# Three rounded products and the maximum's rows laid under one another in the contraction

**Trace summary.** The page is one execution under the profiler, slowest core; times in us unless marked ns, Lnnn a source line. Parts: engine busy times, 40 slices in busy tenths (PEclk is TensorE's granted clock), DMA queues, the critical chain, the costliest instruction groups (busy, mean ns, idle before and its releaser), DMA issues.

```text
span 414.0 us, 5583 instructions; the slowest of 8 cores (409.5 to 414.0 us)
## 1 busy us (share of the span) xinstructions
PE 396.7 (96%) x2208; PEld 297.1 (72%) x2208; DVE 222.9 (54%) x331; ACT 168.8 (41%) x227; POOL 180.0 (43%) x142
## 2 busy tenths in 40 slices
PE   7999999999999989999989899989999999999996
PEld 5888788888888778664434333679887888888884
DVE  4712936638337977367565611461186494463494
ACT  1644361371262161154356475344428326304211
POOL 3576087472272544136184242031925917504032
PEclk9999999999999998699999999999999999999999
DMA  8855025054042000000111130000640723200002
GB/s 213 265 174 188 30 94 199 17 174 130 0 152 103 0 0 2 0 2 2 51 52 52 53 102 2 2 0 2 173 131 18 211 79 106 96 2 1 0 2 101
DMA packets 9386, 30.84 MB, mean 74 GB/s; under 512 B 1040, under 2 KB 1424, under 8 KB 9360
## 3 DMA queue, kind: packets, MB, share of 16 engines
q1 hardware_dynamic: 9360, 30.48, 23.6%
HBM read 29.43 MB, written 1.05 MB: 74 GB/s over the span
## 4 chain that ended last, share of the span: by engine, by line
PE 71%; DVE 17%; ACT 5%; POOL 2%; DMA 2%; issue 2%; SPq 1%; DVEq 0%; POOLq 0%
PE banks L922 36%; PE banks L930 13%; PE banks L975 5%; PE banks L1088 5%; PE banks L1033 3%; DVE neg_max L841 3%; PE banks L984 2%; DMA stage<-weights 2%; PE banks L989 2%; DVE first L740 1%; DVE top L741 1%; PE banks L1015 1%; DVE mag L743 1%; DVE keep L762 1%; DVE h L769 1%
## 5 line engine op out<-in xcount | busy, mean ns | idle before, releaser
L527 POOL TENSOR_TENSOR w<-stage,w 128x1024 fp32r<-128x1024 f32 x26 | 64.9, 2518 | 47.1 <-ACT w L596 47.1
L922 PE MATMUL banks<-xt_hi,w 128*128 128x512 f32 (+1 forms) x304 | 83.4, 358 | 1.0 <-DVE xt_lo L724 0.9
L922 PE MATMUL banks<-xt_hi,wb 128*128 128x512 f32 x256 | 80.1, 390 | 0.9 <-DVE h L782 0.9
L782 DVE TENSOR_TENSOR h<-h,banks 128x512 f32<-128x512 f32 x32 | 21.9, 685 | 97.5 <-ACT h L629 97.5
L629 ACT ACTIVATE h<-banks 128x512 f32<-128x512 f32 x32 | 19.1, 597 | 118.8 <-PE banks L922 118.8
L922 PEld LDWEIGHTS banks<-xt_hi,w 128*128 128x128 f32 x304 | 54.4, 189 | 10.3 <-DVE xt_lo L724 1.6
L922 PEld LDWEIGHTS banks<-xt_hi,wb 128*128 128x128 f32 x256 | 48.1, 188 | 11.8 <-DVE h L782 1.7
L922 PE MATMUL banks<-xt_lo,w 128*128 128x512 f32 (+1 forms) x152 | 54.0, 356 | 0.0
L841 DVE TENSOR_REDUCE neg_max<-banks 128x2 f32<-128x1024 f32 x32 | 38.7, 1220 | 25.4 <-PE banks L975 25.3
L922 PE MATMUL banks<-xt_lo,wb 128*128 128x512 f32 x128 | 49.8, 389 | 0.0
L527 POOL TENSOR_TENSOR odd<-stage,odd 128x1024 fp32r<-128x1024 f32 x8 | 21.4, 2696 | 59.0 <-ACT odd L596 59.0
(11 more groups left out here) (112 smaller groups left out, 539.4 us busy)
## 6 DMA issues: line engine op xcount, KB each, us to landing
stage<-weights SPq DMA_DIRECT2D x53, 512.0 KB, 4.2
residual<-tokens SPq DMA_DIRECT2D x4, 256.0 KB, 4.1
out<-residual SPq DMA_DIRECT2D x3, 256.0 KB, 2.1
cos<-cosines SPq DMA_DIRECT2D x1, 256.0 KB, 9.7
sin<-sines SPq DMA_DIRECT2D x1, 256.0 KB, 10.4
out<-residual SPq DMA_DIRECT2D x2, 128.0 KB, 1.8
ident<-identity SPq DMA_DIRECT2D x1, 64.0 KB, 6.1
```

Source lines behind the costliest of these rows:

```text
L527: pool.tensor_tensor(piece_home(n, 1), stage[:, n % SLOTS, :], piece_home(n, 0).bitcast(FP32), ALU.subtract).then_inc(w_lo_by_pool, 1)
L782: dve.tensor_tensor(h[u % 2][:, r, :], h[u % 2][:, r, :], gu[:, r % 2, 1, :], ALU.mult).then_inc(h_done, 1)
L922: last = nc.tensor.matmul(gu[:, r % 2, kind, at], w[a][:, k, r, :], xt[b][:, k, at], start=k == 0 and n == 0, stop=k == KC - 1 and n == 2)
```

**Timings so far.**

| what | before |
|---|---|
| time, median of 3 runs | 415.66 us (415.59 to 415.96) |
| profiled execution, its own time | 415.82 us |
| its span, slowest core (core 5) | 414.0 us |
| spans of the 8 cores | 409.5 to 414.0 us |
| busy share of PE, DVE, ACT, POOL | 96%, 54%, 41%, 43% |
| share of the chain that ended last: PE, DVE, ACT | 71%, 17%, 5% |
| 32 maxima reductions on VectorE | 1.22 us each |
| 32 exponentials on ScalarE | 1.02 us each |
| 128 KB store from on-chip memory, issue to landing | 1.8 us |

**Task.**

```python
x = x + 0.5 * ffn(layernorm(x))         # silu(x W_gate) * (x W_up), the 2 largest of every 4 kept, then W_down
x = x + attention(layernorm(x))         # 16 query heads, 4 key/value heads, head size 32, rotary positions
x = x + 0.5 * ffn(layernorm(x))
# in attention:
scores = einsum('bhqd,bhkd->bhqk', Qr, Kr) / HEAD_DIM ** 0.5
weights = softmax(scores, axis=-1)
out = einsum('bhqk,bhkd->bhqd', weights, V_rep)
```

**Patch.** For each key head, high, low and high part of the keys are copied under one another on 96 partitions (`k_stack`), and for the query groups 1 to 3 high, high and low part of the queries (`q_stack`). Two more partitions hold ones beside the keys and the maximum's two rows beside the queries. For these groups a max step is one product of 96 rows per head, and a scores step one product of 98 rows per head that includes the subtraction. The copies are DMA transfers issued by SyncE between the weight loads. The interleaving stays for the first ten max steps only. The stacks lie where other weights were, so the last two weight pieces split in the mixer are split later, after the attention's scores, and some steps change their place.

```diff
-        max_rows = wb[:, 3, 0:2 * S].rearrange("p (g n) -> p g n", g=2)
+        max_rows = w0[:, 1, 1, 0:2 * S].rearrange("p (g n) -> p g n", g=2)
+        k_stack = w0[:, 0, 1, :].rearrange("p (h n) -> p h n", h=KVH)
+        q_stack = [None] + [wb[:, g - 1, :].rearrange("p (h n) -> p h n", h=KVH) for g in range(1, CHUNKS)]
...
-                wait(eng, *((projected, len(PROJECTIONS)) if q < 2 else (gu_done, BLOCKS * R) if q < 4 else (out_done, TILES)))
+                wait(eng, *((projected, len(PROJECTIONS)) if q < 2 else (scores_done, SCORE_STEPS) if q < 4 else (out_done, TILES)))
...
+        STACKED = 3 * HEAD
+        ROWS_STACKED = 2
+        TILED_MAXIMA = 10
+
+        def stack_copies(parts, stack, kinds):
+
+            return [(stack[block * HEAD:(block + 1) * HEAD, i, :].bitcast(FP32),
+                     parts[kind][i * HEAD:(i + 1) * HEAD, :].bitcast(FP32))
+                    for i in range(KVH) for block, kind in enumerate(kinds)]
+
+        def wait_stacked(eng, g):
+            eng.wait_ge(k_stacked, 3 * KVH * 16)
+            eng.wait_ge(q_stacked, g * 3 * KVH * 16)
...
         LAST_STEPS = (("out", 0), ("add_out", 0), ("out", 1), ("add_out", 1), ("out_early", 2), ("out", 2),
-                      ("norm_out", 0), ("turn_out", 0), ("add_out", 2), ("out_early", 3), ("norm_out", 1),
+                      ("split_w", 4), ("norm_out", 0), ("turn_out", 0), ("add_out", 2), ("out_early", 3), ("norm_out", 1),
...
-        SPLIT_W_AT = {1: 0, 2: 1, 5: 2, 6: 3, 9: 4}
+        SPLIT_W_AT = {1: 0, 3: 1, 5: 2, 8: 3}
...
-                    splits = kt == TILES - 2 and g < CHUNKS - 1
+                    splits = kt == TILES - 3 and g < CHUNKS - 1
+                    add_scores()
+                    found.append(("value", j))
                     if splits:
                         found.append(("max_split", g + 2))
                     add_scores()
                     if splits:
                         found.append(("max_turn", g + 2))
-                    found.append(("value", j))
-                    add_scores()
                     found.append(("sum", j))
+                    if j == TILES - 1:
+                        add_maxima()
...
-                  if MIXER[at][0] == "scores" and MIXER[at - 1][0] == "max"}
+                  if MIXER[at][0] == "scores" and MIXER[at - 1][0] == "max" and MIXER[at - 1][1] < TILED_MAXIMA}
...
+                if step == "split" and index == 1:
+                    wait_split(sync, index)
+                    for to, source in stack_copies(k_parts, k_stack, (0, 1, 0)):
+                        sync.dma_start(to, source).then_inc(k_stacked, 16)
+                if step == "split" and index >= EARLY:
+                    g = index - EARLY + 1
+                    wait_split(sync, index)
+                    for to, source in stack_copies([q_part(g, low) for low in range(2)], q_stack[g], (0, 0, 1)):
+                        sync.dma_start(to, source).then_inc(q_stacked, 16)
+                if step == "max_turn" and index >= 2:
+                    g = index - 1
+                    sync.wait_ge(rows_done, index + 1)
+                    for i in range(KVH):
+                        sync.dma_start(q_stack[g][STACKED:STACKED + ROWS_STACKED, i, :].bitcast(FP32),
+                                       max_rows[i * HEAD:i * HEAD + ROWS_STACKED, g % 2, :].bitcast(FP32)).then_inc(rows_stacked, 16)
...
+            def stacked_maxima(m):
+                g, t, pair = maxima_of(m)
+                for i in range(2):
+                    last = nc.tensor.matmul(pair_banks(pair_of("max", m))[:, i, :],
+                                            q_stack[g][0:STACKED, 2 * pair + i, t * P:(t + 1) * P],
+                                            k_stack[0:STACKED, 2 * pair + i, :], start=True, stop=True)
+                last.then_inc(max_done, 1)
+
+            def stacked_scores(s):
+                g, kt, pair = scores_of(s)
+                rows = slice(0, STACKED + ROWS_STACKED)
+                for i in range(2):
+                    last = nc.tensor.matmul(pair_banks(pair_of("scores", s))[:, i, :],
+                                            k_stack[rows, 2 * pair + i, kt * P:(kt + 1) * P],
+                                            q_stack[g][rows, 2 * pair + i, :], start=True, stop=True)
+                last.then_inc(scores_done, 1)
...
-                if step == "scores":
+                if step == "scores" and scores_of(index)[0] > 0:
+                    g = scores_of(index)[0]
+                    wait_stacked(pe, g)
+                    if index == 2 * TILES:
+                        pe.wait_ge(ones_stacked, 1)
+                    pe.wait_ge(rows_stacked, g * KVH * 16)
+                    wait_pair_free(pe, pair_of(step, index))
+                    stacked_scores(index)
+                if step == "scores" and scores_of(index)[0] == 0:
```

More of the change, by code:

```diff
@@ L127, in macaron_layer, with q_part @@
         queries = h[1]
-        q_parts = [wb[:, low, :].rearrange("p (g n) -> p g n", g=CHUNKS) for low in range(2)]
-        k_parts = [wb[:, 2, low * S:(low + 1) * S] for low in range(2)]
+        k_parts = [wb[:, 3, low * S:(low + 1) * S] for low in range(2)]
+        def q_part(g, low):
+            if g == 0:
+                return wb[:, 3, (2 + low) * S:(3 + low) * S]
+            at = ((g - 1) % 2 * 2 + low) * S
+            return wb[:, 4, at:at + S]
         keys = mag[:, 0, :]
@@ L195, in macaron_layer @@
         split_hi_done = sem("split_hi_done")
+        ones_stacked = sem("ones_stacked")
+        k_stacked = sem("k_stacked")
+        q_stacked = sem("q_stacked")
+        rows_stacked = sem("rows_stacked")
         split_by_dve = sem("split_by_dve")
@@ L355, in split_of @@
                 return [k_parts[low][:, a:b] for low in range(2)]
-            return [q_parts[low][:, chunk, a:b] for low in range(2)]
+            return [q_part(chunk, low)[:, a:b] for low in range(2)]
         def split_low(eng, p, done):
@@ L512, in _ @@
                 sync.dma_start(table[:], dram).then_inc(tables_loaded, 16)
-            for n in range(SLOTS, PIECES):
+            for n in range(SLOTS, SPLITS_MIXER[0][0] + SLOTS):
+                load_piece(n)
+            for step, index in MIXER:
+                if step == "split" and index == 1:
[13 more added lines that the diff above has]
+                                       max_rows[i * HEAD:i * HEAD + ROWS_STACKED, g % 2, :].bitcast(FP32)).then_inc(rows_stacked, 16)
+                if step == "split_w":
+                    for n in SPLITS_MIXER[index]:
+                        load_piece(n + SLOTS)
+            for n in range(SPLITS_MIXER[-1][-1] + SLOTS + 1, PIECES):
                 load_piece(n)
@@ L580, in _ @@
                     pool.memset(max_columns, 0.0).then_inc(columns_cleared, 1)
+                    pool.wait_ge(gu_done, BLOCKS * R)
+                    pool.wait_ge(columns_cleared, 1)
+                    pool.memset(k_stack[STACKED:STACKED + ROWS_STACKED, :, :].bitcast(FP32), 1.0).then_inc(ones_stacked, 1)
+                    pool.wait_ge(ones_stacked, 1)
                 if step == "rotate" and index not in SUMMED_BY_DVE:
@@ L671, in _ @@
                     act.wait_ge(*((rotated_by_dve, by_dve) if index in SUMMED_BY_DVE else (rotated_by_pool, index + 1 - by_dve)))
+                    if index >= EARLY + 2:
+                        act.wait_ge(q_stacked, (index - EARLY - 1) * 3 * KVH * 16)
                     act.activation(split_of(index)[0], rotation(index)[0], ACT.Copy).then_inc(split_hi_done, 1)
@@ L681, in _ @@
                     act.wait_ge(max_turned, index + 1)
+                    if index == CHUNKS:
+                        act.wait_ge(rows_stacked, KVH * 16)
                     act.activation(max_rows[rows, g % 2, :], pair_banks(pair_of(step, index))[rows, 0, :],
@@ L966, in wait_max @@
                 g, t, pair = maxima_of(m)
-                wait_split(pe, EARLY - 1 + g if g > 0 or t >= TILES // 2 else EARLY - 2)
+                if m < TILED_MAXIMA:
+                    wait_split(pe, EARLY - 1 + g if g > 0 or t >= TILES // 2 else EARLY - 2)
+                else:
+                    wait_stacked(pe, g)
                 wait_pair_free(pe, pair_of("max", m))
+            def stacked_maxima(m):
[13 more added lines that the diff above has]
+                last.then_inc(scores_done, 1)
             def max_products(m, n):
@@ L974, in max_products @@
                     rows = slice((2 * pair + i) * HEAD, (2 * pair + i + 1) * HEAD)
-                    last = nc.tensor.matmul(pair_banks(pair_of("max", m))[:, i, :], q_parts[a][rows, g, t * P:(t + 1) * P],
+                    last = nc.tensor.matmul(pair_banks(pair_of("max", m))[:, i, :], q_part(g, a)[rows, t * P:(t + 1) * P],
                                             k_parts[b][rows, :], start=n == 0, stop=n == len(PASSES) - 1)
@@ L984, in score_products @@
```

(9 more changed lines are left out.)

**Outcome.** Slower: a run takes 4.0% more time than it did.

| what | before | after |
|---|---|---|
| time, median of 4 runs | 415.81 us (415.59 to 416.74) | 432.93 us (431.69 to 433.56) |
| ratio to before, 95% interval | 1 | 1.0403 (1.0387 to 1.0419) |
| profiled execution, its own time | 415.82 us | 433.31 us |
| span of the slowest core | 414.0 us (core 5) | 431.5 us (core 2) |
| mean granted clock of the 8 cores | 0.988 to 1.000 | 0.956 to 0.980 |

A forecast was written before the change was run, and what follows sets the result against it. From 204 us to 260 us the mixer was limited by TensorE and its waits for VectorE. Gains less losses, 9.1 - 0.7 - 2.5 - 1.4 = 4.5 us, gave 411.2 us (407.5 to 414.8 us, 8 in 10).

The forecast's parts named there:

- the copies: Before the first stacked maxima of the third and fourth groups: twelve copies estimated at 3 us, stalls of 2.5 us expected.
- Steps without a maximum: Eleven attention steps: two one-round products replace three rounds and the subtraction, saving about 0.46 us each, 5.1 us.
- Steps with a maximum: Thirteen attention steps: the reduction runs beside scores and values, so a step falls from 2.37 to 2.13 us, saving 3.0 us.
- The first group without its interleaved partners: Three scores steps of the first query group lose their interleaved partner, costing 0.7 us.
- single maxima: Maxima in the attention's steps that stand single were to give back perhaps 1 us.
- The end of the attention: Two weight pieces on GpSimd between second and third normalisation, 4.8 us where 3.0 us were idle: 1.4 us later.
- The strongest way to the other side: Three groups wait some 3 us each, reduction sets paired steps, delayed weights hold gate products: 417 us; slower over 0.2%: 0.07.

**Why the prediction was wrong.**

The forecast was 411.2 us, the measured time 432.93 us, and the time moved the other way.

**The main cause: the copies were costed at 3 us for a stack of twelve, and take 9 us, in series, between the split of a group's queries into high and low part and the first product that needs them stacked.** The prediction put 2.5 us of waiting on them in all; its 3 us were an estimate that no run shows. Each issue holds SyncE's queue for about 0.62 us whatever its size, so twelve take 7.5 us, and TensorE started 1.5 us after the last of them. On the slowest core it stood idle 3.3 us, 2.9 us and 5.1 us. The price of an issue could be read in the kernel before, where the first four weight loads hold SyncE's queue for 0.57 us each (2.26 / 4):

```profile
3.05 2.26 SPq L503 DMA_DIRECT2D stage<-weights  x4
```

Leaving out all copies of the keys and queries gave 413.01 us: the copies cost 19.9 us. With four of twelve the time was 415.5 us; with twelve copies of a quarter of the bytes it stayed at 433.1 us. Issued on two queues, those of the high part ahead of those of the low part, they still cost 6.65 us against leaving them out (419.66 us).

**A consequence that the sum had no term for: the clock.** After an idle wait of 3.3 us TensorE was granted the lower level, 1.2 GHz, for nearly all of the next 10 us (granted 0.52); behind the idle 5.1 us it was the same for about 4 us (granted 0.50 from 236 us to 240 us). Filling the waits with products whose results are not used, the waits not shortened, gave 427.2 us: at least about 5.7 us of the 17 us were the slow clock, and the rest of the copies' 19.9 us, at most about 14.2 us, was the waiting and what it delayed. The Trainium skill, "TensorE: Matmul & The Clock Gate", section "HAM oscillation — how this bites in real kernels", describes a kernel in which each wait for a transfer sends the clock down and the next piece of work starts slow. The trace agrees: a step's maxima took 1.19 us behind the wait and 0.66 us elsewhere.

**A wait was missing too.** The forecast had waits for the third and fourth group of queries and none for the second. That one waited 3.3 us: its split ended at 181.1 us and TensorE was ready for its first stacked maximum at 186.9 us, 5.7 us later, less than the 9 us that a stack takes.

**Steps without a maximum: right in mechanism and size.** Two products of one round in place of three rounds and a subtraction were to save 0.46 us a step, 5.1 us in eleven. The steps fell from 2.13 us to 1.66 us, and the last nine of them gained 3.85 us, of 4.1 us by the forecast.

**Steps with a maximum: the plain step was right, the sum of 3.0 us was not.** With the maximum ahead of the scores, its reduction was to run beside other products, and a step to fall from 2.37 us to 2.13 us. A plain step, with no other work between, took 2.11 us. But between the 9th and the 19th exponential of the attention lie ten steps, and they took 24.66 us before and, without any copies, 25.88 us on the slowest core and 24.85 us on a core whose clock did not fall. There six of the ten steps took 2.11 to 2.14 us, as forecast, and the other four 2.43 us, 3.49 us, 3.04 us and 3.11 us; before, eight took 2.34 to 2.43 us and two 2.93 us and 2.72 us. So what the plain steps gained the others lost, and the sum had no term for these. One of them, of 3.49 us, holds two maxima. In the next VectorE runs two transposes and a reciprocal for the normalisation, and TensorE waits 1.6 us for the reduction behind them. That the order of steps is the whole reason was not tried.

After these ten steps TensorE waited 1.8 us for the split of the last maxima. In the kernel after, VectorE's rounding of 16 columns in it took 2.34 us,

```profile
256.04 2.35 POOL L577 TENSOR_TENSOR w<-stage,w 128x1024 fp32r<-128x1024 f32 x1
...
256.10 2.34 DVE L910 CAST mag<-neg_max 128x16 fp32r<-128x16 f32 x1
```

(start us, us, engine, line) where all five such roundings (of 8 or 16 columns) took 0.17 us or 0.18 us before. It starts 0.06 us after GpSimd's weight subtraction and ends 0.05 us after it: the change put that weight piece at this place. The same wait of 1.8 us, and a rounding of 2.34 us and 2.33 us, stand in the kernels without copies and with a third of them. That it would vanish with the piece elsewhere was not tried.

**The first group without its interleaved partners: nothing in sum.** From the first to the 9th exponential the kernel without copies took 28.69 us, the kernel before 28.53 us. The forecast had 0.7 us lost by scores without a partner and 1 us given back by single maxima; that the two nearly cancel would fit, but they were not measured apart.

**The end of the attention: right in place and size, though not by its own sum.** Forecast was 1.4 us for the two weight pieces on GpSimd between the second and the third normalisation; the figures it named, 4.8 us of work in 3.0 us of idle time, make 1.8 us. From the last exponential to the end the kernel took 155.3 us against 154.1 us, 1.2 us more; the chain of the kernel after runs over those 4.70 us of GpSimd:

```profile
288.51 0.19 POOL offset L593
288.70 4.70 POOL w L577 x2
293.40 0.15 POOL shifted L587
...
294.55 0.82 ACT h L659
```

**The strongest way to the other side** was named and priced at 417 us: some 3 us of waiting for the copies or rows in each of the three groups, steps with a maximum still set by the reduction, and products held up by the delayed weights. The waits came true (3.3 us, 2.9 us and 5.1 us). The steps with a maximum gained nothing in sum, though not because the reduction set the plain ones. But the price was too low by the forecast's own terms: without the 3.0 us of those steps and with 9.0 us of waiting they make 415.7 - 5.1 - 1.0 + 0.7 + 9.0 + 1.4 = 420.7 us. And it had no term for the clock behind the waits.

**What to carry to other kernels.**

Cost a row of small transfers by the time that one issue holds its queue, read from a trace, times their number, plus one landing; then lay that beside the time from the producer to the first consumer. Here the first stack of twelve needed 9 us and had about 6 us. Where TensorE may wait for some microseconds, add the slow clock behind the wait (about a third of the loss here, 5.7 us of 17 us); and where a busy share looks full, read the granted clock and the matmul count beside it.

**What the runs showed of the hardware.**

- An issue holds the issuing queue for about the same time whatever it moves: 0.62 us for 64 KB, 0.61 us for 16 KB (7.33 / 12), 0.63 us for 4 KB on SyncE, and 0.68 to 0.75 us for 64 KB on ScalarE (2.73 / 4 to 3.01 / 4), which does nothing else meanwhile. The Trainium skill, "DMA: Bandwidth & Descriptors", section "Issuing engines are not separate DMA queues", says that issuing from several engines saves only the time to initiate a transfer, usually small beside the transfer itself. Here it was not small: 7.47 us of issuing against 2.0 us from issue to landing of one copy, and a second queue, with the high part's copies issued earlier, brought back 13.3 us.
- A rounding copy of 128x16 on VectorE took 2.34 us in place of 0.18 us while GpSimd subtracted 128x1024 elements, and ended with it. The Trainium skill, "SBUF — State Buffer", section "Who interferes with whom", says that VectorE's copies and casts in their two-port mode and GpSimd exclude each other for a whole instruction, and that whichever starts first goes first. The trace fits that: GpSimd started 0.06 us earlier. That the rounding ran in this mode no run here shows.
